# Two-layer cross-attention: GpSimd makes the low half of layer 1's keys after the norm's scaling and offset, and in the last chunk adds the second bias after VectorE's rows

### What does this kernel compute?

```python
# layer 0
qkv = _ln(x, g1, be1) @ w_qkv + b_qkv
ckv = context @ w_ckv + b_ckv
...
x = x + attn_out                                  # the kernel's x1
hdn = _ln(_ln(x, g2, be2), gf, bf) @ w1 + b1      # scaling g2, offset be2, then the norm "x1_again"
hdn = jax.nn.gelu(hdn, approximate=False)
x = x + (hdn @ w2 + b2)                           # b2: the second bias; the result is x2
# layer 1
Q = (_layer_norm(x, ln_w, ln_b) @ wq.T + bq)
K = (key_value @ wk.T + bk)                       # the kernel's k1
scores = where(key_mask == 0, -1e9, Q K^T / sqrt(8))
out = (softmax(scores) @ V) @ wo.T + bo + x
```

### What does the change do?

The subtraction that makes the low half moves from step 12c+8, ahead of the norm's scaling and offset, to step 12c+9, behind them and behind the second bias. In the last chunk, where VectorE does scaling and offset, GpSimd now waits for the end of VectorE's second pass (`s_offset`) before the second bias; before, it waited only for the first pass (`s_norm["x1"]`). No operation is added or removed.

```diff
                 for c in due(8, s):
                     root(c, "x1")
-                    pool.wait_ge(s_high["k1"], c + 1)
-                    if c > 0:
-                        pool.wait_ge(s_store["k1"], 32 * c)
-                    nc.gpsimd.tensor_tensor(k1_part[:, 1], k1_full[:], k1_part[:, 0], ALU.subtract).then_inc(
-                        s_k1_low, 1)
                 for c in due(19, s, X2):
                     pool.wait_ge(s_norm["x2"], c + 1)
                     nc.gpsimd.tensor_tensor(x2[c % 4][:], x2[c % 4][:], rows(row_bo), ALU.add).then_inc(s_x2_bo, 1)
...
                         nc.gpsimd.tensor_tensor(normed_f[:], normed_f[:], rows(row_g2), ALU.mult).then_inc(s_gain, 1)
                         pool.wait_ge(s_gain, c + 1)
                         nc.gpsimd.tensor_tensor(normed_f[:], normed_f[:], rows(row_be2), ALU.add).then_inc(s_offset, 1)
+                    else:
+
+                        pool.wait_ge(s_offset, c + 1)
                     nc.gpsimd.tensor_tensor(x1[c % 2][:], x1[c % 2][:], rows(row_b2), ALU.add).then_inc(s_x1_b2, 1)
+                    pool.wait_ge(s_high["k1"], c + 1)
+                    if c > 0:
+                        pool.wait_ge(s_store["k1"], 32 * c)
+                    nc.gpsimd.tensor_tensor(k1_part[:, 1], k1_full[:], k1_part[:, 0], ALU.subtract).then_inc(
+                        s_k1_low, 1)
                 for c in due(11, s):
                     root(c, "x1_again")
```

### Where does the old version spend its time?

The page is one execution under the profiler, slowest core; times in us unless marked ns, Lnnn a source line. Parts: engine busy times, 40 slices in busy tenths (PEclk is TensorE's granted clock), DMA queues, the critical chain, the costliest instruction groups (busy, mean ns, idle before and its releaser), DMA issues.

```text
span 425.6 us, 20389 instructions
## 1 busy us (share of the span) xinstructions
PE 372.9 (88%) x8937; PEld 267.7 (63%) x8937; DVE 298.7 (70%) x738; ACT 251.2 (59%) x453; POOL 152.4 (36%) x214
## 2 busy tenths in 40 slices
PE   7569979996999999999999989999898989589885
PEld 3347666664576766767676758676776577445554
DVE  5968685479569974998579956994598469716352
ACT  3336716753866687567847685667566756552552
POOL 6953362047205720274116610661066006402000
PEclk9899968999999999999999999999999999989999
DMA  5872534222533253232525341424112201220201
GB/s 154 265 217 78 175 107 127 65 107 82 160 104 123 71 165 100 99 92 77 155 75 174 96 151 27 157 81 155 40 48 85 78 3 28 68 85 27 77 5 51
DMA packets 43512, 42.89 MB, mean 101 GB/s; under 512 B 4744, under 2 KB 35928, under 8 KB 43424
## 3 DMA queue, kind: packets, MB, share of 16 engines
q1 hardware_dynamic: 41972, 39.87, 30.7%
q0 software_dynamic: 624, 1.26, 1.1%
q10 hardware_dynamic: 828, 0.46, 0.4%
HBM read 23.65 MB, written 17.83 MB: 97 GB/s over the span
## 4 chain that ended last, share of the span: by engine, by line
PE 51%; DVE 25%; ACT 9%; POOL 6%; issue 6%; DMA 2%; ACTq 1%; DVEq 0%; POOLq 0%
PE dense L705 11%; DVE top L1046 7%; PE dense L728 7%; PE mixed L899 5%; PE key L869 4%; PE key L860 4%; ACT probs L538 3%; PE side L932 3%; DVE normed L1014 3%; PE dense L710 3%; DVE normed_f L1014 2%; ACT L538 2%; PE query L819 2%; PE query L827 2%; POOL normed_f L527 2%
## 5 line engine op out<-in xcount | busy, mean ns | idle before, releaser
L538 ACT ACTIVATE probs<-key 128x1024 f32<-128x1024 f32 x96 | 98.3, 1024 | 70.2 <-PE key L869 46.8
L1046 DVE TENSOR_REDUCE top<-query 128x8 f32<-128x1024 f32 (+1 forms) x96 | 116.9, 1218 | 22.0 <-PE query L827 17.7
L467 POOL TENSOR_TENSOR top<-top 128x8 bf16<-128x8 f32 (+1 forms) x96 | 20.3, 213 | 174.5 <-DVE top L1046 174.1
L869 PE MATMUL key<-top_row,spread 48*64 48x128 bf16 x1536 | 47.5, 221 | 0.7 <-ACT top_row L543 0.4
L460 POOL TENSOR_TENSOR rstd_x<-var_eps_x,half 128x4 f32<-128x4 f32 x24 | 24.5, 1020 | 57.6 <-DVE var_eps_x L1008 57.4
L899 PE MATMUL mixed<-probs,v 128*32 128x128 f32 x1024 | 41.5, 279 | 0.0
L860 PE MATMUL key<-q_stack,k_stack 48*64 48x128 f16 x1024 | 39.7, 219 | 0.0
L559 ACT COPY o_t<-mixed 128x256 f32<-128x256 f32 x96 | 35.3, 368 | 5.4 <-PE mixed L907 4.2
L705 PE MATMUL dense<-normed_ft,w 128*128 128x512 f32 x64 | 33.3, 646 | 5.1 <-ACT normed_ft L579 5.1
L869 PEld LDWEIGHTS key<-top_row,spread 48*64 48x64 bf16 x1536 | 32.8, 106 | 4.1 <-ACT probs L538 2.3
L543 ACT COPY top_row<-mixed 128x128 bf16<-128x128 bf16 x96 | 27.1, 282 | 9.1 <-PE mixed L920 9.1
(11 more groups left out here) (124 smaller groups left out, 795.2 us busy)
## 6 DMA issues: line engine op xcount, KB each, us to landing
k_stack<-scratch_k SPq DMA_DIRECT2D x64, 96.0 KB, 2.1
q_stack<-scratch_q SPq DMA_DIRECT2D x64, 96.0 KB
scratch_k<-k_part SPq DMA_DIRECT2D x8, 512.0 KB, 2.9
scratch_k<-k_part SPq DMA_DIRECT2D x16, 256.0 KB, 2.6
scratch_q<-q_part SPq DMA_DIRECT2D x16, 256.0 KB, 3.1
k_stack<-scratch_k SPq DMA_DIRECT2D x64, 48.0 KB
x_in<-in_x SPq DMA_DIRECT2D x8, 256.0 KB, 4.2
scratch_q<-q_part SPq DMA_DIRECT2D x16, 128.0 KB, 2.8
```

The source lines that it names most:

```text
L538: nc.scalar.activation(probs[u.number % 2][:].rearrange("p h q -> p (h q)"), key[:].rearrange("p h x -> p (h x)"), ACT.Exp, scale=SCALE).t ...
L869: ins = nc.tensor.matmul(key[T * n:T * n + T, h, a * P:(a + 1) * P], spread[u.layer][rows, A2 * h + a, T * n:T * n + T], top_row[u.number ...
L1046: nc.vector.tensor_reduce(maxima, query[:].rearrange("p h x -> p (h x)").rearrange("p (a k) -> p a k", a=w), AX_X, ALU.max, negate=True).t ...
```

### What were the times without the change?

| | |
|---|---|
| time, median of 3 runs | 430.37 us (430.18 to 433.33) |
| the profiled execution | 427.47 us, span 425.6 us |
| PE busy | 372.9 us, 88% of the span |
| DVE busy | 298.7 us, 70% |
| ACT busy | 251.2 us, 59% |
| POOL busy | 152.4 us, 36% (214 instructions) |
| chain that ended last, by engine | PE 51%, DVE 25%, ACT 9%, POOL 6%, issue 6% |
| low half of layer 1's keys (L519) | 8 times, 9.2 us, 1154 ns of one |
| second bias (L530) | 8 times, 10.2 us, 1275 ns of one |
| matmuls and weight loads of `top_to_rows` (L920) that waited for GpSimd's split (L467) | 7.9 us, 15 times |
| last chunk: TensorE's transposes (L700, 372.62 us) waited for VectorE's second norm (L1014) | 1.87 us |

### What was expected?

It took chunks 0 to 6 to be bound by GpSimd's in-order chain to the split, which TensorE awaits. Terms: 5.4 - 0.8 - 1.6 = 3.0 us more, 430.4 to 433.4 us; 8 in 10 between 430.0 and 435.6.

### What happened to the run time?

The kernel now needs 1.1% more time.

| | before | after |
|---|---|---|
| time, median | 430.27 us (4 runs) | 435.18 us (434.54 to 436.63, 4 runs) |
| the profiled execution | 427.47 us, span 425.6 us | 435.07 us, span 433.2 us |
| ratio, after to before | | 1.011, 95% interval 1.007 to 1.0151 |
| PE, DVE, POOL busy | 372.9, 298.7, 152.4 us | 373.8, 295.4, 152.5 us |

The change makes the kernel 4.9 us slower, 1.1%. Runs of one kernel differ by up to 1.6% with the mean granted clock, and the ratios are taken over the fast ones, those within 1.5% of the fastest. VectorE is busy 3.3 us less, GpSimd the same and TensorE 0.9 us more; most of what grew is waiting. Every kernel numbers the lines of the engines' programs anew. In the kernel after, the low half of layer 1's keys is L532, the second bias L528, the first norm rows L1017, the last chunk's two passes L1025 and L1031, and the transposes of the split maxima L923.

The account below looks back on a forecast made before the run.

Parts of the forecast that it names:

- the two mechanisms: Chunks 0 to 6: low half delays the split TensorE awaits, 5.4 us lost; last chunk: VectorE's passes run free, 1.7 us won.
- later waits: TensorE's waits after the delayed splits of chunks 0 to 6, said to absorb 0.8 us of the 5.4 us lost.
- allowance of 0.1: Last chunk: bias and low half may hold up PSUM-reading operations and second statistics, cutting the 1.7 us gain by 0.1.

### Why was the prediction right?

The forecast was 433.4 us, 3.0 more than before, with 430.0 to 435.6 as range. The measured time is 435.18, 4.9 more, a ratio of 1.011: in the range near its upper end, and over the 1% that the forecast had put at 0.19, against 0.78 for a change within 1%. The direction and the two mechanisms were right, and the size was 1.9 us short. Two terms were off, one for later waits and one for the clock, and that the others came out so close is in part luck, as told below.

**Main cause: the low half of layer 1's keys was put in front of a small operation that TensorE waits for.** GpSimd's program is in order. Before, the low half (1.16 us) ran while GpSimd had to wait for VectorE's norm rows anyway, in each of chunks 0 to 6. After, it runs behind scaling, offset and second bias, where nothing is idle, and the split of the maxima stands behind it. With the low half moved in chunks 0 to 6 alone the kernel took 436.98 us against 429.60, a ratio of 1.0156 (1.0085 to 1.0226). With it moved one place further, behind that split, the kernel took 428.21 us, a ratio of 0.9981 (0.9942 to 1.0019): the same operations, as late or later, and no loss.

**The size per chunk.** The forecast had 0.84 us: 1.16 for the low half, less 0.32 that VectorE's norm rows get back. The trace has 1.11 on the chain of waits and norm rows of 1.11 instead of 1.45 us (the low half had held up the first of their four instructions), that is 1.11 - 0.34 = 0.77; the stretches from root to root in chunks 2, 3 and 4 grew by 0.78, 0.76 and 0.78 us at a granted clock of 1.00, and by the same again with only chunks 0 to 6 changed. This step was right. Chunk 6 was forecast at 0.4 and grew by 0.35.

**What was expected to be absorbed.** The forecast took off 0.8 us for later waits. Nothing of the kind is seen: where the clock stayed at 1.00, in chunks 2 to 5, the stretches grew by 0.76 to 1.08 us each, so the move's 0.77 came through whole (chunk 5's 1.08 was 0.81 in the kernel with only chunks 0 to 6 changed). This term failed: it should have been zero, and a term for TensorE's clock was missing. The sum hid it. Six chunks at 0.77 (chunks 0 and 1 taken like the others) and one at 0.35 make 5.0 us, and less the last chunk's 1.95 that is 3.0, the forecast's own figure: the 0.8 taken off wrongly was made up by 0.4 too much for the chunks and 0.35 too little for the last one. That is luck.

**The clock, a term the forecast did not have.** The stretch from chunk 1 to chunk 2 grew by 2.00 us, of which 0.8 is the move. TensorE stood still there for 1.10 and then 2.21 us, where it was 1.23 and 1.10 before, and the granted clock behind it fell for some 3 us from 2.4 to 1.2 GHz. The kernel after, the matmuls that ended the two waits, and two parts of the stretch behind them, the last figure but two being the clock:

```profile
106.29 0.30 PE L822 MATMUL query<-hide_key,eye_query 64*64 64x256 bf16 x4 [1.10 <-DVE top L1049]
...
109.69 0.23 PE L923 MATMUL mixed<-identity_b,top 128*32 128x128 bf16 x2 [2.21 <-POOL top L467]
```

```profile
109.40:112.00 2.60, 2.31 (x42) 2.10 (x44) 0.33 (x2) 1.21 (x3) 1.36 (x4) 0.82 0.26 77
112.00:113.00 1.00, 1.00 (x34) 0.83 (x30) 1.00 (x2) 0.22 (x1) 0.00 (x0) 0.50 0.76 202
```

All three traces in which chunk 1's low half stands between the second bias and the split show such a fall (stretches of 46.04, 47.07 and 45.85 us), and none of the four others (43.70 to 44.04 us, clock 1.00). The Trainium skill, "TensorE: Matmul & The Clock Gate", section Part 1, says that the clock goes to half when the engine was idle and comes back after sustained work, and that the moment varies from run to run. The trace's granted clocks of 1.00 and 0.50 are its two levels; what the moment hangs on no run here shows. The long wait is not shown to be what does it: with 8 matmuls run in it, the clock was down before they began, in the part from 3.4 to 7.0 us behind chunk 1's root (clock 0.63, behind waits of 0.72 and 1.10 us), while in the kernel after the clock fell only behind the long wait. With the 8 matmuls the kernel took 433.41 us, ratio 1.0106 (1.0036 to 1.0176). What starts the fall is open. Its cost in that stretch is 1.2 us in the kernel after, 2.2 in the one with only chunks 0 to 6 changed, and 1.0 in the one with the 8 matmuls (2.00, 3.03 and 1.81 less 0.8).

The times bear a clock term out. Over 21 of the 23 runs of the kernel before, the slowest two left out, with mean granted clocks from 0.959 to 0.980, a line laid through them has 2.4 us more for every 0.01 of clock less. The change's four runs have a mean clock of 0.963, those 21 one of 0.971: by this estimate 2.1 us of its loss go with the clock. At the same clock the line leaves the change 3.8 us slower, the kernel with only chunks 0 to 6 changed 5.2 slower (the trace's sum for them is 5.0), the one with only the last chunk changed 1.2 faster, and the one with the low half behind the split 1.8 faster. Whether the move lowers the clock in most runs or these four had it low by chance is open: with the 8 matmuls added the four runs had a mean of 0.975.

**The last chunk gives back.** The forecast took VectorE's two passes from 1.97 and 2.26 to 1.25 us each, 1.7 off, less 0.1. They took 1.14 each, and from the root to the second statistics the kernel needs 4.75 us instead of 6.70, so 1.95. With the last chunk changed alone the kernel took 427.99 us, ratio 0.9951 (0.9912 to 0.9989). The forecast's 0.94 for the last three instructions of a pass was too long by 0.07: they take 0.87, and the 0.07 before is the end of the first, which GpSimd held. The allowance of 0.1 for the bias and low half beside later work was not needed.

**Why the passes were slow.** In these runs a VectorE instruction that reads two operands in SBUF stands still until a GpSimd addition or subtraction is done; it is not merely slower. In the kernel before, the low half ends at 364.31 and the second bias at 366.60. The timeline of VectorE from a later start shows that only one instruction of each pass is held, and that the other three begin 0.07 us behind GpSimd's end and take their usual time:

```profile
364.38 0.87 DVE L1022 SCALAR_TENSOR_TENSOR normed_f<-x,mean_var_x,row_g 128x128 f32<-128x128 f32 x3
...
366.67 0.87 DVE L1028 SCALAR_TENSOR_TENSOR normed_f<-normed_f,rstd_x,row_be 128x128 f32<-128x128 f32 x3
```

With the low half put behind the bias and the bias left at its old place, the first pass took 1.14 us, and the second, which then met both GpSimd operations, 3.15. Together they took 4.29, against 4.23 before: only the wait for VectorE's second pass turns the move into a gain. The Trainium skill, "SBUF — State Buffer", section Who interferes with whom, has a VectorE instruction with two SBUF inputs contend with a GpSimd instruction that reads SBUF, and the shared port pair as an exclusive lock. By that rule, the trace agrees for these passes, whose held instructions ended at 364.38 and 366.67, just behind GpSimd's; beside GpSimd's comparison of the mask VectorE ran on for most of the time, as the last section shows.

**What is not explained.** The medians differ by 4.9 us, the two traces by 7.6; 3.44 of the latter lie ahead of the first changed instruction, at a granted clock of 0.88 against 0.97, and are no effect of the change. The 4.16 us left are 6.07 lost in chunks 0 to 6 less 1.91 won from the last root to the end. Both hold effects of the clock, so that the 1.91 comes so close to the 1.95 of VectorE's passes proves nothing: the clock was 0.92 and then 1.00 in that part before, and 1.00 and then 0.94 after.

### What carries over to other kernels?

On an engine whose program is in order, an operation costs little where the engine waits anyway (here 0.34 us, by which it held up another engine's rows), and its full time once it is put where the engine is the chain. Before moving it, look at what stands behind its new place: here a 0.2 us split that TensorE waited for made 1.1 us count seven times, and one place further no loss was seen. Where GpSimd and VectorE share operands in SBUF, delay GpSimd's operation until VectorE's pass is over, and move all that overlap it: moving one only blocks another pass. The two places that paid, behind the split in chunks 0 to 6 and behind VectorE's second pass in the last chunk, were not run together.

### What did the runs show of the hardware?

Which VectorE instructions GpSimd holds up differs by instruction. Beside GpSimd's additions and subtractions of 128x512 values, statistics of SBUF rows kept their 0.86 us for four, and an operation that reads PSUM and one SBUF operand its 0.74, while the two-operand pass over SBUF stood still. The norm rows, which read one array in SBUF, stood still too: in chunk 5 of the kernel before they began at 279.73, and the second of their four instructions only at 280.33, when the low half ended. So did a single tiny addition of epsilon to 128x4 values (L1011), in chunk 0 of the kernel after, timeline of VectorE:

```profile
65.72 0.83 DVE L1011 TENSOR_SCALAR var_eps_x_again<-mean_var_x_again 128x4 f32<-128x4 f32 x1
```

It takes 0.17 us elsewhere; here it began beside the low half (65.37 to 66.52) and ended at 66.55. GpSimd's comparison of the mask, which reads one array, held VectorE's norm rows up only near its own end. Timelines of the kernel before, the second VectorE row being the last of the first one's four instructions:

```profile
356.93 1.99 POOL L512 TENSOR_SCALAR mask_row<-mask_in 128x512 f16<-128x512 int32 x1
...
357.60 1.39 DVE L1014 TENSOR_SCALAR normed<-x,mean_var_x,rstd_x 128x128 f32<-128x128 f32 x4
...
358.36 0.63 DVE L1014 TENSOR_SCALAR normed<-x,mean_var_x,rstd_x 128x128 f32<-128x128 f32 x1
```

The comparison runs to 358.92. The first three instructions began 0.25 us apart, as they do with nothing beside them; the last took 0.63 us, where it takes 0.34 elsewhere, and ended at 358.99.
